# Bias lines, loads and the first two normalisations of a two-block cross-attention kernel, moved between queues and engines

## What was changed

The one-hot table gets a load and a tile of its own, ahead of the other constants. Normalisations 0 and 1 (both chunks) are applied on ScalarE as scale times x plus shift; for that VectorE negates the mean and GpSimd computes the shift, one small operation each. The list of SyncE's loads is reordered (the side weights `ls` first, `lk1` behind `bt`, `lv1` ahead of `bt`, `lf` ahead of `lp`), as are the pieces of all engines and the banks. `FILL` is empty, so no matmul on zeros is left at any place. The new PROGRAMS stand in full; of HOMES, which changes throughout, only the head is shown.

```diff
--- before.py
+++ after.py
@@ -58,6 +58,9 @@
 
     c = {}
     rows = np.arange(P)
+    oh = np.zeros((P, NL))
+    oh[bucket(S - 1 - np.arange(NL)), np.arange(NL)] = 1
+    c["onehot"] = oh
     c["ident"] = np.eye(P)
     c["smask"] = rows[:, None] % (2 * DH) // DH == np.arange(2)[None, :]
     c["minus"] = -1.0 * (rows[:, None] % 32 == np.arange(2 * KT)[None, :])
@@ -66,9 +69,6 @@
         for half in range(2):
             ones[half * S:(half + 1) * S, m, 2 * m + half] = 1
     c["dsum"] = ones.reshape(P, -1)
-    oh = np.zeros((P, NL))
-    oh[bucket(S - 1 - np.arange(NL)), np.arange(NL)] = 1
-    c["onehot"] = oh
     c["first"] = np.tile(np.arange(E, 0, -1)[None, :], (P, 1))
     return {k: np.asarray(v, dtype=np.float32) for k, v in c.items()}
 
@@ -85,16 +85,17 @@
 
 NBANKS = 8
 SQUARE_ON_DVE = {(3, 1)}
+NORMALISED_ON_ACT = {(0, 0), (0, 1), (1, 0), (1, 1)}
 ADDED_ON_DVE = {(0, 1), (1, 1)}
 
 
 HOMES = {}
 for _text in """
-    bl 5 | ea0 0 2 | eb0 5 4 | ea1 0 3 | eb1 2 2 | c0 1 0 | c2 5 6 | c3 3 5 | c1 4 7 | pa 0 4 | pb 7 6 | x0 7 4
+    bl 1 | ea0 5 4 | eb0 6 2 | ea1 1 5 | eb1 6 4 | c3 1 3 | c1 7 5 | c0 5 1 | c2 0 4 | pb 5 4 | pa 2 3 | x0 6 6
...
-FILL = {("sa", 0): 7, ("x0", 0): 1, ("t0", 0): 2, ("q0", 1): 2, ("w0", 1): 2, ("x2", 1): 1, ("r1", 1): 1, ("sr", 0): 1}
+FILL = {}
 
 
 PROGRAMS = {
     "sp": """
-        lx/0 lc/0 ls/0 lk0/0 lq0/0 lx/1 le/0 bl/0 lk1/0 bm/0 lv0/0 bt/0 lr/0 lb/0 lp/0 lf/0 lv1/0 tf/0 tg/0 tu/0
+        ls/0 lc/0 lx/0 lx/1 lq0/0 lk0/0 le/0 bl/0 lv0/0 bm/0 lv1/0 bt/0 lr/0 lk1/0 lb/0 lf/0 lp/0 tu/0 tf/0 tg/0
         tw/0 tx/0 ya/0 yb/0 ya/1 yb/1
     """,
     "pool": """
-        n0a/0 n0a/1 kb0/0 n1a/0 n1a/1 e0/0 kb1/0 e1/0 e0/1 e1/1 n2b/0 n2a/0 n2a/1 ub/0 n2b/1 n3a/0 n3a/1 c2/0
-        c0/0 c1/0 c3/0 c0/1 c2/1 c1/1 yb/0 ya/0
+        n0a/0 n0a/1 kb0/0 n1a/0 kb1/0 e0/0 n1a/1 e1/0 e0/1 e1/1 n2a/0 n2b/0 n2b/1 n2a/1 ub/0 n3a/0 n3a/1 c3/0
+        c0/0 c2/0 c1/0 c1/1 c0/1 c2/1 ya/0 yb/0
     """,
     "act": """
-        x0/0 bl/0 q0/0 x0/1 es/0 k0/0 q0/1 t0/0 z0a/0 z0b/0 et/0 w0/0 t0/1 d0/0 v0/0 we0/0 we1/0 we2/0 z0b/1
-        z0a/1 w0/1 we3/0 x1/0 d0/1 v0/1 sf0/0 g/0 sf1/0 e0/0 x1/1 h/0 e1/0 g/1 sf2/0 sf3/0 e0/1 sp/0 e1/1 h/1
-        tg/0 tf/0 tx/0 x2/0 tw/0 q1/0 x2/1 q1/1 t1/0 z1a/0 z1b/0 t1/1 z1a/1 z1b/1 v1/0 w1/0 w1/1 d1/0 d1/1 v1/1
-        x3/0 l/0 x3/1 c2/0 c0/0 l/1 c1/0 c3/0 c0/1 c2/1 c1/1 c3/1
+        k0/0 n0b/0 x0/0 n0b/1 bl/0 q0/0 x0/1 es/0 q0/1 t0/0 z0b/0 z0a/0 et/0 w0/0 d0/0 v0/0 t0/1 we0/0 we1/0
+        we2/0 we3/0 z0a/1 z0b/1 n1b/0 x1/0 w0/1 sf0/0 d0/1 sf1/0 sf2/0 g/0 v0/1 e0/0 sf3/0 sp/0 e1/0 n1b/1 h/0
+        x1/1 tg/0 g/1 e0/1 tx/0 e1/1 h/1 tf/0 tw/0 x2/0 q1/0 x2/1 t1/0 q1/1 z1a/0 z1b/0 w1/0 t1/1 d1/0 v1/0
+        z1a/1 z1b/1 w1/1 d1/1 v1/1 x3/0 l/0 c3/0 x3/1 c0/0 l/1 c2/0 c1/0 c1/1 c0/1 c2/1 c3/1
     """,
     "dve": """
-        n0a/0 k0/0 sa/0 n0b/0 n0a/1 ka0/0 n0b/1 q0/0 bl/0 m0/0 q0/1 ka1/0 m0/1 a0/0 va0/0 d0/0 g0/0 f0/0 r0/0
-        we0/0 we1/0 o0/0 n1a/0 n1b/0 d0/1 x1/0 r0/1 g/0 o0/1 n1a/1 n1b/1 we2/0 x1/1 we3/0 g/1 b/0 e2/0 sf/0 sp/0
-        e3/0 n2a/0 b/1 e2/1 a1/0 n2b/0 e3/1 n2a/1 n2b/1 g1/0 m1/0 va1/0 m1/1 f1/0 tf/0 tg/0 tx/0 tw/0 d1/0 d1/1
-        r1/0 r1/1 o1/0 n3a/0 o1/1 n3b/0 n3a/1 x3/0 n3b/1 l/0 x3/1 sr/0 c2/0 l/1 c0/0 c1/0 c3/0 c0/1 c2/1 c1/1
-        c3/1 yb/0 ya/0 ya/1 yb/1
+        k0/0 sa/0 n0a/0 n0a/1 bl/0 ka0/0 q0/0 m0/0 q0/1 va0/0 m0/1 d0/0 a0/0 g0/0 r0/0 f0/0 o0/0 n1a/0 we0/0
+        we1/0 we2/0 ka1/0 x1/0 d0/1 va1/0 g/0 r0/1 we3/0 o0/1 n1a/1 sf/0 x1/1 g/1 sp/0 b/0 e2/0 e3/0 n2a/0 b/1
+        e2/1 n2b/0 a1/0 e3/1 n2a/1 g1/0 n2b/1 m1/0 f1/0 tf/0 m1/1 d1/0 tx/0 tw/0 r1/0 tg/0 o1/0 n3a/0 d1/1 n3b/0
+        r1/1 x3/0 o1/1 l/0 n3a/1 n3b/1 sr/0 x3/1 l/1 c3/0 c0/0 c2/0 c1/0 c1/1 c0/1 c2/1 c3/1 ya/0 yb/0 ya/1 yb/1
     """,
     "pe": """
-        sa/0 bl/0 x0/0 ka0/0 q0/0 x0/1 m0/0 q0/1 t0/0 s0/0 z0/0 ka1/0 m0/1 w0/0 va0/0 t0/1 d0/0 g0/0 v0/0 f0/0
-        r0/0 s0/1 z0/1 o0/0 w0/1 d0/1 x1/0 v0/1 r0/1 g/0 ea0/0 o0/1 eb1/0 eb0/0 ea1/0 x1/1 h/0 eb2/0 eb0/1 b/0
-        g/1 ea0/1 ea2/0 ea1/1 ea3/0 eb1/1 eb3/0 h/1 ea2/1 b/1 eb2/1 ea3/1 eb3/1 x2/0 q1/0 g1/0 x2/1 m1/0 q1/1
-        va1/0 t1/0 m1/1 s1/0 z1/0 f1/0 t1/1 s1/1 z1/1 v1/0 w1/0 w1/1 d1/0 v1/1 d1/1 r1/0 r1/1 o1/0 o1/1 x3/0
-        sr/0 l/0 x3/1 c2/0 c0/0 l/1 c1/0 c3/0 c0/1 c2/1 c1/1 c3/1 pa/0 pb/0 yb/0 pa/1 ya/0 ya/1 pb/1 yb/1
+        sa/0 bl/0 x0/0 ka0/0 q0/0 x0/1 m0/0 q0/1 t0/0 s0/0 z0/0 va0/0 m0/1 w0/0 v0/0 d0/0 g0/0 r0/0 f0/0 t0/1
+        o0/0 s0/1 z0/1 va1/0 ka1/0 w0/1 x1/0 v0/1 d0/1 eb0/0 g/0 r0/1 ea0/0 ea1/0 o0/1 eb1/0 h/0 ea3/0 ea2/0
+        x1/1 eb2/0 b/0 g/1 ea0/1 eb0/1 ea1/1 eb1/1 eb3/0 h/1 eb2/1 b/1 ea2/1 ea3/1 eb3/1 x2/0 q1/0 g1/0 m1/0
+        x2/1 f1/0 q1/1 t1/0 s1/0 z1/0 m1/1 w1/0 v1/0 d1/0 t1/1 s1/1 z1/1 r1/0 o1/0 w1/1 v1/1 d1/1 r1/1 x3/0 o1/1
+        l/0 sr/0 c3/0 c0/0 x3/1 c2/0 l/1 c1/0 c1/1 c0/1 c2/1 c3/1 pa/0 ya/0 pb/0 yb/0 pa/1 ya/1 pb/1 yb/1
     """,
 }
 ORDERS = {e: [(w.split("/")[0], int(w.split("/")[1])) for w in text.split()] for e, text in PROGRAMS.items()}
@@ -221,8 +221,8 @@
         bank = [es.enter_context(nc.psum_tensor(f"ps{n}", [P, 512], F32)) for n in range(NBANKS)]
 
 
-        con_s = sb("con_s", [P, CW])
-        c_s = {k: con_s[:, at:at + n] for k, (at, n) in CONSTS.items()}
+        con_s, onehot = sb("con_s", [P, CW - NL]), sb("onehot", [NB, NL])
+        c_s = {k: con_s[:, at - NL:at - NL + n] for k, (at, n) in CONSTS.items() if k != "onehot"}
         ident = c_s["ident"]
         ctx_s = sb("ctx_s", [P, KT, S])
         wq0_s, wk0_s, wkq1_s = sb("wq0_s", [P, KT, D]), sb("wk0_s", [P, KT, D]), sb("wkq1_s", [P, 2 * KT, D])
@@ -247,7 +247,7 @@
         y = xs[0]
         xn = 2 * [sb(f"xn{n}", [P, TT, D]) for n in range(2)]
         st6, mv = [sb(f"st{n}", [P, TT, 6]) for n in range(4)], [sb(f"mv{n}", [P, TT, 2]) for n in range(4)]
-        ve, rstd = [sb(f"ve{n}", [P, TT]) for n in range(4)], [sb(f"rstd{n}", [P, TT]) for n in range(4)]
+        ve, rstd, shift = ([sb(f"{k}{n}", [P, TT]) for n in range(4)] for k in ("ve", "rstd", "shift"))
         neghalf = sb("neghalf", [P, TT])
         xT = 4 * [sb("xT", [P, KT, T])]
         xh, xl = (4 * [sb(f"x{k}", [P, KT, T], F16)] for k in "hl")
@@ -322,15 +322,15 @@
 
             return freed[HOMES[name, c][k]], turn(name, c, k) + 1
 
-        ld_x = [sem(f"ld_x{c}") for c in range(CH)]
+        ld_x, ld_oh = [sem(f"ld_x{c}") for c in range(CH)], sem("ld_oh")
         ld_con, ld_rel, ld_ctx, ld_moe, ld_rt, ld_fc, ld_wp, ld_side = (
             sem("ld_" + n) for n in "con rel ctx moe rt fc wp side".split())
         ld_wq0, ld_wk0, ld_wkq1, ld_wvo = sem("ld_wq0"), sem("ld_wk0"), sem("ld_wkq1"), [sem(f"ld_wvo{l}") for l in range(2)]
         ld_wk, ld_wq = (ld_wk0, ld_wkq1), (ld_wq0, ld_wkq1)
         ld_b = sem("ld_b")
         zeroed, zeros_set, sel_ready = sem("zeroed"), sem("zeros_set"), sem("sel_ready")
-        ln_var, ln_rstd, xn_ready, xh_ready = (
-            [sem(f"{k}{n}") for n in range(4)] for k in ("ln_var", "ln_rstd", "xn_ready", "xh_ready"))
+        ln_var, ln_rstd, xh_ready = ([sem(f"{k}{n}") for n in range(4)] for k in ("ln_var", "ln_rstd", "xh_ready"))
+        xn_ready = [[sem(f"xn_ready{n}{c}") for c in range(CH)] for n in range(4)]
         kraw_ready, kb16_ready, kbs_ready, vb_ready, q32_ready, q16_ready, rdx_ready = (
             [sem(f"{k}{l}") for l in range(2)]
             for k in ("kraw_ready", "kb16_ready", "kbs_ready", "vb_ready", "q32_ready", "q16_ready", "rdx_ready"))
@@ -456,8 +456,11 @@
                 def piece(c):
                     pool.wait_ge(zeroed, 1)
                     pool.wait_ge(ln_var[n], c + 1)
-                    pool.tensor_tensor(rstd[n][:, tiles(c)], ve[n][:, tiles(c)], neghalf[:, tiles(c)],
-                                       ALU.pow).then_inc(ln_rstd[n], 1)
+                    ins = pool.tensor_tensor(rstd[n][:, tiles(c)], ve[n][:, tiles(c)], neghalf[:, tiles(c)], ALU.pow)
+                    if (n, c) in NORMALISED_ON_ACT:
+                        chain.link(ins)
+                        ins = pool.tensor_tensor(shift[n][:, tiles(c)], mv[n][:, tiles(c), 0], rstd[n][:, tiles(c)], ALU.mult)
+                    ins.then_inc(ln_rstd[n], 1)
                 return piece
 
             def masked_keys(l):
@@ -531,7 +534,8 @@
         @block.scalar
         def _(act):
             act.dma_start(rel_s[:], rel).then_inc(ld_rel, 16)
-            act.dma_start(con_s[:], con).then_inc(ld_con, 16)
+            act.dma_start(onehot[:], con[0:NB, 0:NL]).then_inc(ld_oh, 16)
+            act.dma_start(con_s[:], con[:, NL:CW]).then_inc(ld_con, 16)
 
             def tables(c):
 
@@ -552,6 +556,14 @@
                         act.activation(xT[n][:, :, cols(c)], src, ACT.Copy).then_inc(emptied(f"x{n}", c)[0], 1)
                     else:
                         act.activation(xh[n][:, :, cols(c)], src, ACT.Copy).then_inc(xh_ready[n], 1)
+                return piece
+
+            def normalised(n):
+                def piece(c):
```

(23 more changed lines are left out.)

## The program it belongs to

```python
def _layernorm(x, axis=-1, eps=1e-05):
    m = jnp.mean(x, axis=axis, keepdims=True)
    v = jnp.var(x, axis=axis, keepdims=True)
    return (x - m) / jnp.sqrt(v + eps)

def _L0_xattn_ref(query_states, key_value_states, wq, wk, wv, wo, rel_bias):   # 16 heads of 16
    q, k, v = shape(query_states @ wq, T), shape(key_value_states @ wk, S), shape(key_value_states @ wv, S)
    bias = compute_bias(rel_bias, T, S)          # rel_bias[bucket(s - t)], 32 buckets
    scores = jnp.einsum('bhtd,bhsd->bhts', q, k) + bias
    weights = jax.nn.softmax(scores, axis=-1)
    attn = jnp.einsum('bhts,bhsd->bhtd', weights, v)
    return attn.transpose(0, 2, 1, 3).reshape(B, T, D) @ wo

def _L0_ffn_ref(x, router_w, router_b, expert_w, expert_b):                    # top 1 of 8 experts
    probs = jax.nn.softmax(xt @ router_w + router_b, axis=-1)
    gate, idx = jnp.max(probs, axis=-1), jnp.argmax(probs, axis=-1)
    out_all = jnp.einsum('th,ehd->ted', xt, expert_w) + expert_b[None, :, :]
    return gate[:, None] * jnp.take_along_axis(out_all, idx[:, None, None], axis=1)[:, 0, :]

def _L1_ffn_ref(x, fast_b, w_fc, w_proj, u, v, gate):                          # ternary weights
    h = _bitlinear(x, w_fc) + gate * (x @ v.T @ fast_b.T @ u.T)
    r = jnp.maximum(h, 0.0)
    return _bitlinear(r * r, w_proj)

x = x + _L0_xattn_ref(_layernorm(x), ctx, ...)      # normalisation 0
x = x + _L0_ffn_ref(_layernorm(x), ...)             # normalisation 1
x = x + _L1_xattn_ref(_layernorm(x), ctx, ctx, ...) # normalisation 2: with biases on q, k, v, out, scale 1/4
x = x + _L1_ffn_ref(_layernorm(x), ...)             # normalisation 3
```

## The kernel as it stood

| | us |
|---|---|
| time before, median of 3 runs | 128.64 (128.02 to 129.31) |
| the profiled execution | 128.82 |
| its span on the slowest core (the eight: 121.7 to 127.0) | 127.0 |
| TensorE matmul busy | 104.8 (83%) |
| VectorE, ScalarE, GpSimd busy | 78.8, 65.6, 41.0 |

### One profiled run, no edit

How to read it: one execution, slowest core, us unless ns; L and a number is a source line. 1 busy time by engine, 2 the same in 40 slices (tenths; PEclk the granted TensorE clock), 3 DMA queues, 4 the chain that set the end, 5 groups by cost and what they waited for, 6 DMA issues and landing times.

```text
span 127.0 us, 2256 instructions; the slowest of 8 cores (121.7 to 127.0 us)
## 1 busy us (share of the span) xinstructions
PE 104.8 (83%) x791; PEld 68.2 (54%) x795; DVE 78.8 (62%) x203; ACT 65.6 (52%) x147; POOL 41.0 (32%) x63
## 2 busy tenths in 40 slices
PE   5459967549999968999999977858997947999990
PEld 2059754423576536554444435636555736888770
DVE  0434584027592647767898896749934876358972
ACT  4002185901590678354799956355666013999600
POOL 8802100000000020159747902000696030588350
PEclk9999999855999999999999999995599999999999
DMA  3999415999991000000000000000089400000004
GB/s 91 220 358 304 139 7 152 136 262 258 363 350 48 0 0 0 0 0 8 0 0 0 0 0 3 3 5 0 16 167 154 81 0 0 5 0 0 0 0 165
DMA packets 9070, 10.46 MB, mean 82 GB/s; under 512 B 6428, under 2 KB 7364, under 8 KB 8676
## 3 DMA queue, kind: packets, MB, share of 16 engines
q1 hardware_dynamic: 8868, 10.09, 30.8%
q10 hardware_dynamic: 192, 0.24, 0.5%
HBM read 8.47 MB, written 0.55 MB: 71 GB/s over the span
## 4 chain that ended last, share of the span: by engine, by line
PE 54%; DVE 13%; DMA 11%; ACT 9%; issue 6%; POOL 2%; SPq 2%; DVEq 0%; POOLq 0%
PE ps L1061 25%; DMA bmax<-bias_lines 6%; DMA vfb_s<-vfb 4%; PE ps L1202 4%; PE ps L1232 3%; PE ps L1245 3%; PE ps L1118 3%; PE ps L1196 2%; ACT prob L689 2%; DVE st L892 2%; DVE mx L862 2%; DVE x L889 2%; PE ps L1312 2%; DVE rl L1018 2%; PE ps L1164 2%
## 5 line engine op out<-in xcount | busy, mean ns | idle before, releaser
L459 POOL TENSOR_TENSOR rstd<-ve,neghalf 128x2 f32<-128x2 f32 x8 | 5.6, 696 | 54.4 <-DVE ve L832 54.4
L862 DVE TENSOR_REDUCE mx<-ps 128x8 bf16<-128x512 f32 x16 | 9.9, 682 | 5.1 <-PE ps L1153 2.8
L584 ACT ACTIVATE prob<-ps 128x512 f32<-128x512 f32 x16 | 8.3, 602 | 7.9 <-PE ps L1215 7.9
L1061 PE MATMUL ps<-ewh,xh 128*128 128x512 f16 x32 | 12.1, 379 | 0.0
L1061 PE MATMUL ps<-ewh,xl 128*128 128x512 f16 x32 | 12.1, 379 | 0.0
L1061 PE MATMUL ps<-ewl,xh 128*128 128x512 f16 x32 | 12.1, 379 | 0.0
L522 POOL TENSOR_TENSOR ew_s<-prob 128x512 f32<-128x512 f32 x7 | 8.4, 1211 | 5.7 <-ACT prob L689 5.6
L1018 DVE TENSOR_TENSOR rl<-ew_s,rh 128x512 f16<-128x512 f32 x8 | 7.8, 1000 | 3.5 <-POOL ew_s L522 3.4
L1118 PE MATMUL ps<-con_s,xn 128*128 128x128 f32 x32 | 5.6, 299 | 2.9 <-DVE xn L839 2.9
L1367 PE MATMUL ps<-xh,tfc 128*128 128x256 f16 x32 | 7.9, 273 | 0.0
L1368 PE MATMUL ps<-xl,tfc 128*128 128x256 f16 x32 | 7.9, 273 | 0.0
(11 more groups left out here) (185 smaller groups left out, 256.0 us busy)
## 6 DMA issues: line engine op xcount, KB each, us to landing
ew_s<-ew SPq DMA_DIRECT2D x1, 2048.0 KB, 11.3
wvo_s<-wvo SPq DMA_DIRECT2D x2, 512.0 KB, 12.6
wp_s<-wp SPq DMA_DIRECT2D x1, 1024.0 KB, 11.8
wfc_s<-wfc SPq DMA_DIRECT2D x1, 1024.0 KB, 13.6
bst<-bias_lines SPq DMA_DIRECT2D x2, 320.0 KB, 10.6
x<-x SPq DMA_DIRECT2D x2, 256.0 KB, 4.3
wkq_s<-wkq SPq DMA_DIRECT2D x1, 512.0 KB, 5.4
out<-x SPq DMA_DIRECT2D x4, 128.0 KB, 1.8
```

The lines of the kernel that those rows point to most:

```text
L584: act.activation(prob[l][:].rearrange("p (m r) t -> p m r t", m=KT)[:, :, r, cols(c)], psum(f"s{l}", c, r)[:].rearrange("p (m t) -> p m t" ...
L862: dve.tensor_reduce(dst, src, X, ALU.max).then_inc(emptied(f"m{l}", c, r)[0], 1)
L1061: last = pe.matmul(dst, lhsT, rhs, start=n == 0, stop=n == len(terms) - 1)
```

## On the chip

New time over old: 1.0086, so slower.

| | us |
|---|---|
| changed kernel, median of 20 runs | 129.51 (128.86 to 136.43) |
| before, beside it, median of 20 runs | 128.25 (127.63 to 129.64) |
| ratio, 95% interval | 1.0086 (1.0049 to 1.0124) |
| profiled execution, its slowest span | 130.09, 128.3 |
| TensorE matmul, VectorE, ScalarE, GpSimd busy | 103.9, 74.9, 69.7, 41.6 |

So the change made the kernel 0.9% slower, where 3% faster was forecast.

The account below looks back on a forecast made before the run. Where the change acts, the bias lines' way through DRAM was taken to bound the kernel. The sum was 128.6 - 4.5 + 1.0 + 0.6 - 1.3 = 124.4 us, range 121.0 to 128.4.

Parts of the forecast that it names:

- the bias lines' way through DRAM: First attention: the chain from the side weights' load over VectorE's copy to the read of bmax, ending at 27.30 us.
- VectorE's late copy: Before the read of bmax: VectorE copies the bias lines at 16.54 us, 4.9 us after ScalarE, behind the queries' copy.
- 4.5 us come off the chain: Bias lines ahead of the read of bmax: both engines' copies done near 12 us, so 4.5 us saved.
- 1.0 for the experts' weights: At the earlier read of bmax: the experts' weights still move then, giving back 1 us.
- the rest follows: After the bmax wait: TensorE fills it with necessary work, and VectorE's and ScalarE's slack lets the rest follow; no separate size.
- the new second half gains 1.3 us: Second attention: its new order and the banks gain 1.3 us, weakly held.
- the way to the other side: First 20 us and second attention: without zero matmuls the clock falls, x loads third; 130.1 us; slower by over 1%: 0.12.
- the normalisations on ScalarE cost 0.6 us on the path: Normalisations: GpSimd's shift and VectorE's negation, some 0.2 us each beside a 0.69 us power; two such steps add 0.6 us.

## Looking back

### Why the prediction was wrong

**The main cause.** The change shortens the work of a core that keeps its clock and puts float32 products under the half-clock stretches of a core that doesn't, and the slowest of eight cores counts. (Half clock is a granted clock of 0.50 of full speed; a product is a matmul of TensorE, and bmax is the table of biases that the first attention reads back from DRAM.) In the profiled execution a core of the changed kernel with no such stretch took 120.5 us and the slowest, with some 13.6 us at half clock, 128.3 us. Over the recorded executions the median core fell from 125.4 to 123.0 us, while the slowest of eight rose from 126.8 to 127.7 us. Here is the same output product of the first attention in that execution, on the core at full clock and on the slowest (timeline: start, us, engine, line, operation):

```profile
31.14 1.97 PE L1076 MATMUL ps<-wvo_s,att 128*128 128x256 f32 x8 [0.35 <-DVE att L891]
```

```profile
33.95 3.65 PE L1076 MATMUL ps<-wvo_s,att 128*128 128x256 f32 x8 [0.35 <-DVE att L891]
```

It loses 1.7 us. The sums of chunk 0 (1.93 us against 1.07) and its weighted values (1.89 against 1.05) lose 1.7 us more, together 3.4 us, which is what the two cores part by between the read of bmax and the router (21.9 and 25.3 us). In these windows (us, PE, PEld, DVE, ACT, POOL busy, granted clock, DMA share, GB/s) the same is seen, first the fast core, then the slow:

```profile
24.00:31.00 7.00, 5.76 (x63) 2.86 (x51) 4.22 (x11) 3.96 (x8) 0.00 (x0) 1.00 0.99 292
31.00:38.00 7.00, 6.87 (x38) 5.02 (x39) 6.67 (x18) 4.48 (x5) 2.21 (x2) 1.00 0.38 126
```

```profile
24.00:31.00 7.00, 6.17 (x58) 2.65 (x58) 2.48 (x4) 3.06 (x5) 0.00 (x0) 0.76 0.97 246
31.00:38.00 7.00, 5.63 (x27) 3.83 (x29) 4.03 (x16) 5.06 (x8) 0.00 (x0) 0.76 0.73 263
```

The slow core has two stretches here, the second over the output product, with the chain of chunk 0 (sums, inverses, attention, output) behind them serially. In the kernel before, the one stretch of 6.8 us lies at 24 to 32 us on six of eight cores, over the products on bmax, which take 2.0 us at either clock level, and the maxima on VectorE, whose operations take 0.68 us in it as elsewhere; its output product runs at full clock. Its slowest core:

```profile
24.40:31.20 6.80, 4.96 (x44) 2.30 (x43) 3.49 (x9) 1.13 (x2) 0.00 (x0) 0.50 0.91 231
```

```profile
27.43 2.01 PE L1164 MATMUL ps<-bmax,identb 128*128 128x256 bf16 x8 [1.84 <-DMA bmax<-bias_lines]
41.09 1.99 PE L1061 MATMUL ps<-wvo_s,att 128*128 128x256 f32 x8
```

In the kernel before with only the bias lines early, a core with that stretch takes 21.6 us from bmax to router and one without 20.2. So 6.8 us at half clock cost 1.4 us there and 3.4 us in the changed kernel. The second half shows the same: from the start of the last expert product to the end of the span, 6.8 us at half clock cost 1.6 us in the kernel before (52.3 against 50.7 us) and 3.0 to 3.3 in the changed one (52.1 to 52.4 against 49.1), and 3.0 again where the new second half was put behind the old first half (53.7 against 50.7). In detail, behind the first scores of the second attention the changed kernel's fast core takes 38.3 us and its slow one 41.6, and the last output product takes 3.50 us against 1.97. By the Trainium skill, page "TensorE: Matmul & The Clock Gate", section "Part 1: The HAM clock gate (the "warmup" mystery)", TensorE falls to 1.2 GHz when idle and returns to 2.4 GHz when busy, and the count of matmuls run at the lower clock varies from run to run; the trace agrees on the two levels (0.50 and 1.00 of full speed), and the cores of one execution here do differ. Which piece of the new order moved the stretches over the float32 products was not tried by itself.

**Step by step.**

- That the bias lines' way through DRAM bounds the first attention, and that VectorE's late copy was to blame: right. With that one piece moved in the kernel before, the time fell from 128.42 to 125.73 us.
- That 4.5 us come off the chain, less 1.0 for the experts' weights: mis-sized. The copy moved from 16.54 to 12.97 us, 3.6 us, since ScalarE's copy came at 12.68 and not near 12. The store of 7 KB of lines then took 3.3 us instead of 1.6 to land (median of three), and 4.8 where it was issued at 11.2 us, as it goes out while the experts' 2 MB arrive. The products on bmax came 2.2 us earlier on the slowest core, and 1.2 by the median of the eight. ScalarE's copy is not what cost this: with the lines early in the kernel before, VectorE's copy started 1.9 us earlier still, and the read was issued no earlier (17.7 against 17.6 us). By the Trainium skill, page "DMA: Bandwidth & Descriptors", section "Queues, rings and completion order", each DMA engine consumes the descriptors of a ring in order; the lengthening here agrees with that, though no run issued the lines without the weights.
- That the rest follows, as VectorE and ScalarE have slack: this is the step that failed. From the product on bmax to the router the slowest core took 25.3 us instead of 21.1 (the router stands behind one expert piece more, 1.3 us), and to the last expert product 50.6 instead of 47.2 us. Even a core at full clock took 47.2 us there, where one of the kernel before with early lines took 46.4; beside the clock this and the later start of the products on bmax cost a core at full clock 2.0 us by the last expert product (71.3 against 69.3 us). The windows' busy shares told of slack, but the pieces are one chain from engine to engine, and TensorE's links in it are float32 products which the low clock lengthens.
- That the new second half gains 1.3 us: wrong for the slowest core. On a core at full clock it does gain in the changed kernel (49.1 us from the start of the last expert product to the end of the span, where the three cores of before without a stretch there have 50.7). A part of that may only be the values of the second attention, 0.66 us of TensorE, which were moved ahead of the experts. Behind the old first half with early lines it gained nothing on such a core (50.7 us with either second half), and the time was 127.44 us instead of 125.73.
- That taking the zeros out could cost through the clock: this was named as the way to the other side, put in the first 20 us and in the second attention, and given at 130.1 us. The time came near it, 129.5, but mostly not by that way: the first 25 us stayed at full clock, and in the second attention the slowest core had 6.8 us at half clock before and after (what they cost grew from 1.6 to 3.3 us). Putting the zeros back gave 1.5 us (2.2 by the ratios) of the 3.8 that the rest of the change costs (129.5 less 125.7), so a part of it does hang on them; taking them out of the old order cost nothing measurable (1.0008).
- That the normalisations on ScalarE cost 0.6 us on the path: the start of the products on bmax moves by 0.3 us in the median (1.1 on the earliest core) when they go back to VectorE, and the time does not follow within its spread. Two lengths were under-sized: for chunk 0 of normalisation 1 the power took 1.59 us and the shift 0.62 on GpSimd, not 0.69 and 0.2; for the other pieces 0.70 and 0.2 held.

**What does not explain it.** The order of the transposed maxima and scores of chunk 1, for the most part: put back, the scores start 3 us earlier and the router no earlier on a core at full clock, and the time was 128.77 us, by the ratios to before 1.1% under the changed kernel's. Zero matmuls in the waits of both attentions hold the clock at 0.973 and more and still give 130.07 us, because they lengthen the chain by more than they save. So the low clock accounts for the spread between cores, and filling the waits is no remedy at this dose. How much of the 3.8 us each half holds stays open: the new second half behind the old first one costs 1.7 us, which would leave some 2 us to the first, but the old second half put behind the new first one gives back only 0.2 us (129.30 us). What decides which core gets a half-clock stretch stays open.

### What to carry to other kernels

When the metric is the slowest of many cores, read the spread of cores beside the page of one: a change can make the median core 2.4 us faster and the time slower. For each stretch at half clock ask what lies beneath it; here a float32 product on the path paid nearly double (3.65 us against 1.97), a maximum on VectorE nothing (0.68 us at either level). And try the one moved piece with a named wait by itself, before it is shipped with a new order of everything: it was worth 2.4% here (1.7 to 3.0%), and the package lost it.

### What the hardware showed beyond that

- GpSimd's power of 128x2 elements, 0.70 us elsewhere, took 1.59 us beside VectorE's split of the experts' weights. The slowest core of the changed kernel:

```profile
38.99 3.67 DVE L826 SCALAR_TENSOR_TENSOR ewl<-ew_s,sc,ewh 128x1024 f16<-128x1024 f32 x3
39.22 1.59 POOL L459 TENSOR_TENSOR rstd<-ve,neghalf 128x2 f32<-128x2 f32 x1 [24.57 <-DVE ve L847]
40.89 0.62 POOL L462 TENSOR_TENSOR shift<-mv,rstd 128x2 f32<-128x2 f32 x1
```

VectorE's operation reads two tiles in SBUF and takes 1.28 us; the three start 1.2 us apart. The power starts within the first and ends 0.5 us after it (40.81 against 40.27), the shift ends just behind the second (41.51 against 41.46). The Trainium skill, page "SBUF — State Buffer", section "SBUF: two separate sides", says that a VectorE operation with two SBUF inputs and a GpSimd operation that reads SBUF exclude each other for a whole instruction. The lengthening of GpSimd's two agrees; VectorE's three kept the 1.28 us of the fourth, which ran without them, so it did not wait in turn. In the kernel before, the same power of normalisation 1 ran ahead of that work and took 0.69 us.
- Products of bf16 with 256 columns on bmax took 2.0 us for eight on cores at either clock, while the float32 ones took 1.9 times as long at half clock.
